# A convolution, attention and expert layer on one core: the second norm, the router and the preparation of the experts' weights rearranged

**Profile.** How to read it: one execution, slowest core, us unless ns; L and a number is a source line. 1 busy time by engine, 2 the same in 40 slices (tenths; PEclk the granted TensorE clock), 3 DMA queues, 4 the chain that set the end, 5 groups by cost and what they waited for, 6 DMA issues and landing times.

```text
span 397.8 us, 5816 instructions
## 1 busy us (share of the span) xinstructions
PE 382.7 (96%) x1902; PEld 301.0 (76%) x1902; DVE 314.1 (79%) x710; ACT 275.4 (69%) x528; POOL 152.9 (38%) x206
## 2 busy tenths in 40 slices
PE   8899999999999999999998999999999999998994
PEld 3678895777888888888886888888877767645772
DVE  2798947688998998898998898899898165657745
ACT  1567666687698888888878888888886201557880
POOL 7400005297355645325514469667400000225015
PEclk9999999999999999999999999999999999999999
DMA  7990000000000000000001900000000000000002
GB/s 270 368 351 10 0 2 0 3 0 0 2 1 0 2 1 2 1 0 2 0 2 38 386 4 1 0 2 2 2 0 0 2 0 2 0 0 1 2 0 105
DMA packets 5263, 15.52 MB, mean 39 GB/s; under 512 B 690, under 2 KB 1906, under 8 KB 4978
## 3 DMA queue, kind: packets, MB, share of 16 engines
q1 hardware_dynamic: 4802, 14.19, 9.8%
q10 hardware_dynamic: 432, 0.97, 0.7%
HBM read 14.08 MB, written 1.08 MB: 38 GB/s over the span
## 4 chain that ended last, share of the span: by engine, by line
PE 81%; DVE 9%; ACT 6%; issue 2%; POOLq 0%; POOL 0%; DVEq 0%; ACTq 0%
PE ps L1186 13%; PE ps L1188 13%; PE ps L1187 13%; PE ps L1280 7%; DVE nmax_all L1668 3%; PE ps L1168 3%; PE ps L919 3%; PE ps L1170 3%; PE ps L1169 3%; PE ps L1062 3%; PE ps L1099 2%; PE ps L1106 2%; PE ps L1028 2%; PE ps L1051 1%; ACT conv_e L892 1%
## 5 line engine op out<-in xcount | busy, mean ns | idle before, releaser
L1668 DVE TENSOR_REDUCE nmax_all<-ps 128x1 f32<-128x1024 f32 x128 | 156.2, 1220 | 18.1 <-PE ps L1188 17.2
L790 ACT ACTIVATE exps<-ps,nmax_all 128x1024 bf16<-128x1024 f32 x128 | 142.6, 1114 | 35.8 <-DVE diag_all L1673 34.7
L1186 PE MATMUL ps<-qT_hi,kT_hi 128*128 128x512 f32 x256 | 103.3, 403 | 0.3 <-ACT exps L790 0.3
L1188 PE MATMUL ps<-qT_hi,kT_lo 128*128 128x512 f32 x256 | 100.8, 394 | 0.0
L1187 PE MATMUL ps<-qT_lo,kT_hi 128*128 128x512 f32 x256 | 100.4, 392 | 0.0
L1188 PEld LDWEIGHTS ps<-qT_hi,kT_lo 128*128 128x128 f32 x256 | 48.1, 188 | 10.8
L1186 PEld LDWEIGHTS ps<-qT_hi,kT_hi 128*128 128x128 f32 x256 | 48.1, 188 | 10.7 <-ACT exps L790 3.1
L1187 PEld LDWEIGHTS ps<-qT_lo,kT_hi 128*128 128x128 f32 x256 | 48.2, 188 | 7.5 <-issue 0.2
L530 POOL CAST qT_hi<-xq 128x341 fp32r<-128x341 f32 (+1 forms) x45 | 21.1, 469 | 83.1 <-ACT xq L772 82.0
L532 POOL TENSOR_TENSOR qT_lo<-xq,qT_hi 128x341 fp32r<-128x341 f32 (+1 forms) x45 | 41.6, 925 | 3.6
L1673 DVE CUSTOM_DVE_ANT_0 diag_junk<-ps,ident 128x128 f32<-128x128 f32 x128 | 35.8, 280 | 0.0
(11 more groups left out here) (234 smaller groups left out, 650.3 us busy)
## 6 DMA issues: line engine op xcount, KB each, us to landing
xs_first<-a_store SPq DMA_DIRECT2D x4, 512.0 KB, 5.5
xs_second<-a_store SPq DMA_DIRECT2D x4, 512.0 KB, 8.4
wqkv<-laid_qkv_weights SPq DMA_DIRECT2D x1, 1536.0 KB, 6.7
wvT<-laid_qkv_weights_T SPq DMA_DIRECT2D x1, 1536.0 KB, 10.1
xq<-laid_x_queries SPq DMA_DIRECT2D x2, 512.0 KB, 6.3
xk<-laid_x_keys SPq DMA_DIRECT2D x2, 512.0 KB, 7.7
x<-in_x SPq DMA_DIRECT2D x1, 1024.0 KB, 13.0
w<-in_L_ffn_W SPq DMA_DIRECT2D x1, 1024.0 KB
```

Source lines behind the costliest of these rows:

```text
L790: a.activation(exps[:, n % 2, :], slot(score_slot(col)), ACT.Exp, bias=nmax_all[:, col:col + 1], accum_out=sum_all[:, col:col + 1]).then_i ...
L1186: mm(tgt, keys_hi, qT_hi[:, u % 2, at], start=True, stop=False)
L1188: last = mm(tgt, keys_lo, qT_hi[:, u % 2, at], start=False, stop=True)
L1668: v.tensor_reduce(nmax_all[:, col:col + 1], slot(place), AX_X, ALU.max, negate=True)\
```

**Starting point.**

| what | value |
|---|---|
| median of 3 runs | 399.25 us (399.21 to 399.42) |
| the profiled execution's own time | 399.49 us |
| its span | 397.8 us, 5816 instructions |
| busy in the span | PE 382.7, DVE 314.1, ACT 275.4, POOL 152.9 us |
| start of the second norm of image 1, first reduction of the router, first hidden product | 341.84, 351.83, 358.92 us |

**Computes.**

```python
    t = t + _L1_ffn_ref(_ln_t(t), ...)            # _ln_t: (v - mean) / sqrt(var + eps) over the 128 values

    # _L1_ffn_ref(x, ...), with 8 experts, K = 2
    logits = jnp.mean(x, axis=1) @ Wr + br        # one row of 8 for each image
    routing_weights = jax.nn.softmax(logits, axis=-1)
    capacity = float(math.ceil(N * CAPACITY_FACTOR / E))
    expected_loads = routing_weights.sum(axis=0) * (N / B)
    scale = jnp.where(expected_loads > capacity, capacity / expected_loads, 1.0)
    routing_weights = jax.nn.softmax(routing_weights * scale, axis=-1)
    top_w, top_i = jax.lax.top_k(rw_tok, K)
    top_w = jax.nn.softmax(top_w, axis=-1)
    h = gelu(x @ W1[e] + b1[e])                   # exact gelu, 128 -> 256
    y = h @ W2[e] + b2[e]                         # 256 -> 128
    out = _layer_norm(sum of top_w * y over the two experts + x, gamma, beta)
```

**Patch.** In the second norm, for image 1: the mean and its subtraction become one product with `centre_w` (identity less 1/128), as the first norm has it. ScalarE squares straight from the bank and VectorE copies the centred values afterwards. Chunks 2 and 3 get a root and a reciprocal each. `add_beta(1)` moves ahead of the squares, the rows for the logits of image 0 and the rounding of all four chunks move behind the roots, the rounding behind the Exp table too. Chunk 3's row for the logits is made by VectorE. TensorE's logits of image 0 move behind the last spread, and many fillers go.

In the router: the greatest values and their indices are taken from the second softmax's input, which has the same order as its output. Pairs of small instructions become one over both images. The bound of the second softmax is the greatest value, found already. The pair's weights are 0.5 -/+ 0.5 tanh(half the difference). The Gelu table is loaded ahead of the tanh.

Ahead of and in the network: GpSimd waits for the indices of one image at a time, copies b1, and makes W2's parts of three of the four pairs (three instructions for a pair, with a product stored at first in the free `diagonal`) and both biases' sums. VectorE makes the pair (0, 0). `hidden` waits for `w1_lo` only at its last two products, `outputs` for `hid_lo` only at its third. TensorE's order is hidden 0, 1, 2, then outputs(n), hidden(n + 3). Elsewhere the diff only puts other semaphores in place of some.

```diff
-        LN_PARTS = [((0,), (1,), (2, 3)), ((0, 1), (2, 3)), ((0, 1), (2,), (3,))]
+        LN_PARTS = [((0,), (1,), (2, 3)), ((0, 1), (2,), (3,)), ((0, 1), (2,), (3,))]
@@ GpSimd
-            pool.wait_ge(idx_ready, 2)
             pool.wait_ge(xs_used, UNITS)
...
+            def first_layer(b, k):
+                n = b * TOPK + k
+                pool.wait_ge(idx_ready, b + 1)
+                e = chosen_at[n] = pool.value_load(top_i[0:1, b, k:k + 1], min_val=0, max_val=E - 1)
+                chosen = w1[:, bass.ds(e, 1), :].rearrange("p o f -> p (o f)")
+                g.tensor_copy(w1_hi[:, b, k, :], chosen).then_inc(w1_ready, 1)
+                g.tensor_copy(b1s[:, b, k, :], b1_all[:, bass.ds(e, 1), :]...).then_inc(b1_ready, 1)
+                pool.wait_ge(w1_ready, 2 * n + 1)
+                g.tensor_tensor(w1_lo[:, b, k, :], chosen, w1_hi[:, b, k, :].bitcast(F32), ALU.subtract)\
+                    .then_inc(w1_ready, 1)
...
+            def second_layer(b, k):
...
+                step(g.tensor_tensor(weighted, chosen, rs_[:, 10 + k, b:b + 1].broadcast_to([P, FF]), ALU.mult))
+                g.tensor_copy(hi_, weighted).then_inc(w2_ready, 1)
+                pool.wait_ge(w2_ready, 2 * n - 1)
+                g.tensor_tensor(lo_, weighted, hi_.bitcast(F32), ALU.subtract).then_inc(w2_ready, 1)
+                pool.wait_ge(w2_ready, 2 * n)
...
+            first_layer(0, 0)
+            first_layer(0, 1)
...
+            second_layer(0, 1)
+            second_bias(0, 0)
+            second_bias(0, 1)
+            sum_biases(0)
+            first_layer(1, 0)
+            first_layer(1, 1)
+            second_layer(1, 0)
+            second_layer(1, 1)
+            second_bias(1, 0)
+            second_bias(1, 1)
+            sum_biases(1)
@@ ScalarE
             add_beta(0)
+            add_beta(1)
+            for c in (2, 3):
+                act.wait_ge(LN[1]["mean"], c + 1)
+                a.activation(squares[:, c * 512:(c + 1) * 512], bank(2 + c), ACT.Square).then_inc(LN[1]["square"], 1)
+            root(1, 1, 0)
             chunk_mean(0)
             chunk_mean(1)
+            root(1, 2, 3)
+            load_table(ACT.Exp)
             round_tokens(0)
-            square(1, 2)
-            square(1, 3)
             round_tokens(1)
-            root(1, 1, 0)
-            load_table(ACT.Exp)
-            add_beta(1)
             chunk_mean(2)
             round_tokens(2)
-            chunk_mean(3)
             round_tokens(3)
...
+            load_table(ACT.Gelu)
             act.wait_ge(r_in, 3)
-            a.activation(rs_[:, 8, :], rs_[:, 7, :], ACT.Exp).then_inc(r_exp, 1)
-            load_table(ACT.Gelu)
+            a.activation(rs_[:, 8, :], rs_[:, 7, :], ACT.Tanh, scale=0.5).then_inc(r_exp, 1)
@@ TensorE
-            keep_warm(2, 4)
+            keep_warm(2, 2)
             pe.wait_ge(t1_ready, 6)
-            channel_means(1, 2, t1, "mean", 4)
-            channel_means(1, 3, t1, "mean", 5)
-            keep_warm(2, 5)
+            centred_product(2, 4, 1, t1)
+            centred_product(3, 5, 1, t1)
             variances(1, 1, 0, 2)
-            variances(1, 1, 0, 3)
-            keep_warm(2, 3)
+            keep_warm(2, 1)
+            variances(1, 2, 3, 3)
...
+            spread(1, 2, 1)
...
+            spread(1, 3, 6)
             logits(0)
             logits(1)
             logit_biases(0)
-            spread(1, 2, 1)
-            spread(1, 3, 3)
-            keep_warm(0, 6)
+            keep_warm(0, 3)
             logits(2)
             logits(3)
             logit_biases(1).then_inc(lg_ps, 1)
             keep_warm(0, 4)
-            for signal, count, times in ((r_exp, 2, 6), (r_in, 2, 4), (r_exp, 4, 4), (idx_ready, 2, 6)):
+            for signal, count, times in ((r_exp, 2, 6), (r_in, 2, 5)):
...
             hidden(0)
             hidden(1)
-            keep_warm(7, 2)
+            hidden(2)
             for n in range(8):
                 outputs(n)
-                if n + 2 < 8:
-                    hidden(n + 2)
+                if n + 3 < 8:
+                    hidden(n + 3)
@@ VectorE
-            centre(1, 2, t1, 4)
-            centre(1, 3, t1, 5)
+            for c in (2, 3):
+                dve.wait_ge(LN[1]["square"], c + 1)
+                v.tensor_copy(centred[:, c * 512:(c + 1) * 512], bank(2 + c)).then_inc(LN[1]["centred"], 1)
...
+            dve.wait_ge(LN[1]["out"], 4)
+            v.tensor_scalar(mbb[:, 3, :], token_w[:, :], mb[:, 3:4], None, ALU.mult).then_inc(mb_last, 1)
...
+            step(v.tensor_tensor(rt[:, 3, :, :], rt[:, 2, :, :], of_images(2).broadcast_to([P, 2, E]), ALU.mult))
             step(v.tensor_tensor(rt[:, 4, 0, :], rt[:, 3, 0, :], rt[:, 3, 1, :], ALU.add))
-            step(v.tensor_scalar(rt[:, 4, 1, :], rt[:, 4, 0, :], float(N // 2), None, ALU.mult))
...
-            softmax_input(rt[:, 5, :, :], 3)
-            softmax_output(4, 6, 7, 4)
             for b in range(2):
-                v.max(rt[:, 8, b, :], rt[:, 7, b, :]).then_inc(dve_step, 1)
+                v.max(rt[:, 8, b, :], rt[:, 5, b, :]).then_inc(dve_step, 1)
...
+            v.tensor_scalar(rs_[:, 3, :], rt[:, 8, :, 0], -1.0, None, ALU.mult).then_inc(r_in, 1)
             for b in range(2):
-                v.max_index(top_i[:, b, :], rt[:, 8, b, :], rt[:, 7, b, :]).then_inc(idx_ready, 1)
+                v.max_index(top_i[:, b, :], rt[:, 8, b, :], rt[:, 5, b, :]).then_inc(idx_ready, 1)
+            dve.wait_ge(idx_ready, 2)
+            first = dve.value_load(top_i[0:1, 0, 0:1], min_val=0, max_val=E - 1)
+            dve.wait_ge(r_exp, 4)
...
-            second_layer(0)
+            v.tensor_scalar(hi_, chosen, rs_[:, 10, 0:1], None, ALU.mult).then_inc(w2_first, 1)
+            dve.wait_ge(w2_first, 1)
+            v.scalar_tensor_tensor(lo_, chosen, rs_[:, 10, 0:1], hi_.bitcast(F32), ALU.mult, ALU.subtract)\
+                .then_inc(w2_first, 1)
...
             hidden_remainder(0)
             hidden_remainder(1)
-            second_layer(1)
```

More of the change, by code:

```diff
@@ L273, in build @@
         vb3_ready, norm_consts = sem("vb3_ready"), sem("norm_consts")
-        vb_ps, vb_sb, vbT_ps, vbT_sb = (sem(n) for n in ("vb_ps", "vb_sb", "vbT_ps", "vbT_sb"))
+        vb_ps, vb_sb, vbT_sb = (sem(n) for n in ("vb_ps", "vb_sb", "vbT_sb"))
         def ln_sems(k):
             return {n: sem(f"ln{k}_{n}") for n in (
-                "mean", "centred", "square", "var", "sqrt", "rstd", "diagonal", "spread", "out")}
+                "mean", "centred", "square", "var", "sqrt", "rstd", "diagonal", "spread", "out") if (k, n) != (2, "mean")}
         LN = [ln_sems(k) for k in range(3)]
@@ L1083, in channel_means, with centred_product @@
                     .then_inc(LN[k][name], 1)
[L1085 to L1088 removed]
+            def centred_product(c, n, k=0, source=x1):
+                mm(bank(n), centre_w[:, :], source[:, c * 512:(c + 1) * 512], start=True, stop=True)\
+                    .then_inc(LN[k]["mean"], 1)
             def variances(k, part, n, c):
@@ L1360, in hidden @@
                     mm(tgt, w1_hi[:, b, k, of], xn_lo[:, at], start=False, stop=False)
-                    mm(tgt, w1_lo[:, b, k, of], xn_hi[:, at], start=False, stop=True).then_inc(h_ps, 1)
+                pe.wait_ge(w1_ready, 2 * (b * TOPK + k) + 2)
+                for f in range(FC):
+                    of = slice(f * P, (f + 1) * P)
+                    mm(bank(2 * (n % 2) + f), w1_lo[:, b, k, of], xn_hi[:, at], start=False, stop=True).then_inc(h_ps, 1)
             def outputs(n):
```

139 lines of the change are left out of this document (65 added, 74 removed).

**Outcome.** The kernel now needs 1.2% less time.

| what | before | after |
|---|---|---|
| median of the runs | 399.23 us (399.19 to 399.42) | 394.43 us (394.35 to 394.55) |
| ratio | 1 | 0.988, 95% interval 0.9868 to 0.9891 |
| the profiled execution: own time, span | 399.49, 397.8 us | 394.35, 392.6 us |

A forecast was written before the change was run, and what follows sets the result against it. Bound: step latency in norm and router, TensorE's product count and order in the network. Norm 2.2, router 3.0 and network 1.7 make 6.95 us off span 397.80, giving 390.85, or 392.3 us as the runs' median; range 391.0 to 394.9.

The forecast's parts named there:

- rival 1: Whole kernel: as forecast, spread 391.2 to 393.4 us, with waits and covers moving it either way; chance 0.62.
- Norm stage: Second layer norm up to the router's first reduction: reduction at 349.6 instead of 351.83, 2.2 us gained.
- Router: Reduction to first hidden product: 3.0 us gained, 1.9 of index latency and 1.1 of GpSimd's waits and W1's low part.
- the cover is 0.7 us: Ahead of W1's work: GpSimd through with the tokens' low parts at 352.5, needed at 353.2; only excess is on the path.
- rival 4: Router: tokens' low parts or index search come later, by a shared port or slower semaphore; 393.2 to 394.4 us, chance 0.08.
- First hidden product and GELU: Start of the hidden products: first product at 353.7 against 358.92, first GELU at 355.2 against 359.98.
- Network: Expert products: TensorE's queue full from hidden(2), last rounding at 376.1 against 383.05; order and W2 preparation give 1.7 us.
- Tail: After the last rounding: as before, the Sqrt load is last before residual(3), 2.98 us after that rounding's start; no gain.
- rival 2: Pair's weights in the router: tanh forces two table loads, first GELU 1.9 us later, 394.2 us; chance 0.11.
- rival 3: Network: GpSimd is the bound, a wait for W2 or W1 replaces VectorE's; 393.5 to 394.5 us, chance 0.12.
- high sum: GpSimd's weight preparation with two-input instructions at up to 1.25 us: 2 us spare before TensorE asks, so no cost.
- rival 5: Router to network: TensorE's clock falls as 11 of 22 fillers go; 403 us with half the products, 410 with all; chance 0.07.

The follow-up runs named there:

- norm alone: The kernel before with only the norm stage of the change: 398.56 us, ratio 0.9982.
- router alone: The kernel before with only the router of the change, b1 and all of W2 staying on VectorE: 398.21 us, ratio 0.9985.

**Why the prediction was right, and where it was off.**

The time lies 2.1 us above the forecast and inside its range; direction and mechanism held, the size was too large. It lies outside the spread of the forecast itself (rival 1, 391.2 to 393.4, at 0.62). The range held by the room that it had for rivals 2 to 4, and one of them, at 0.08, is what came. Step by step, with the two profiled executions' shift of 0.43 taken out:

- **Norm stage:** 1.91 against 2.2. Squares, copies, roots and diagonals came as written: the last diagonal's end at 346.14 is 346.57 on the clock of before, against 346.5. The 0.3 was lost in TensorE's queue behind it: the spreads ended 0.2 later and the logits of image 0 took 0.76, not 0.65.
- **Router:** my sum of what goes and comes was right, which the kernel with the low parts late shows: 3.72 from reduction to cast, against 3.7. In it two errors of 0.1 cancel: image 0's index was there 2.69 behind the reduction rather than 2.8, and the cast 1.03 behind the index rather than 0.92. The step that failed is the move of the tokens' roundings and low parts. I asked only when GpSimd would be free (352.5 against 353.2, "the cover is 0.7 us"), and it was free in time (352.26). I didn't ask what the run holds back on VectorE while it lasts. Two instructions costed at 0.2, and worth 0.17 when nothing holds them, took 0.52 and 1.18: 0.35 + 1.01 = 1.36 us, with the low parts that now end 2.8 into the router rather than 1.4. This is **rival 4**, at 0.08, "by a shared port", 0.8 to 2 us, 393.2 to 394.4, but not with the sign that I gave for it: the cast didn't start straight behind a low part, GpSimd had been idle for 2.32 by then. The shared port delayed the index and not GpSimd. The rows stood in front of me: I used 0.72 against 1.25 to price GpSimd's lateness, and read the 0.52 of the earlier trace rows as what two scalings cost.
- **First hidden product and GELU:** 0.45 and 1.54 behind the cast and the product, against 0.4 and 1.5. Right.
- **Network:** 21.30 against 20.9. Hidden(2) started 2.07 behind the GELU (forecast 2.0); from there to the end of outputs(5) 17.90 rather than 17.6; the last roundings 0.08 and 1.33 behind that end. The queue's count was right, at 0.3 too little: two products, behind a wait and behind a variance, took 0.31 instead of 0.23, and the last one's end lies 0.16 behind the start of the next, which the sum left out. Of the 1.77 gained the order gives 0.7, and W2 of image 1 on GpSimd 0.14; the remaining 0.9 is left for what comes off VectorE for image 0, for W1's late low part and for the products with `hid_lo` that moved to third place; these weren't separated.
- **Tail:** as before, 14.73 against 14.75, with 2.97 from last rounding to residual against 2.98.
- **Tanh (rival 2):** false; no load beside it. The page "ScalarE: Activation LUTs" of the Trainium skill, section "Table sets: the hidden batching unit", doesn't name tanh in gelu's set; the trace has tanh behind the Gelu load at 0.19 us without another, and the trace decides.
- **GpSimd as the bound (rival 3):** false. The three instructions of its first W2 pair took 0.66, 0.47 and 1.06, and none of the others more than 1.06, under the 1.25 of my high sum; no product waited for GpSimd behind the first.
- **Clock (rival 5):** full in every stretch of the changed kernel, but closer than I put it. I looked between the last filler and hidden(2); the hole is 1.63 us ahead of the last fillers, made by the same waits. And the price was far too high: I let the low clock last for half or all of 96 products, and where it fell it lasted for eight at most and cost 0.9 to 1.1 us up to the first GELU. The sum for half of them was wrong too: 48 x 0.19 above 392.3 is 401.4, not 403.

"SBUF — State Buffer" in the Trainium skill, section "SBUF: two separate sides", gives the rule that would have found it: the pair of ports that VectorE and GpSimd share is locked by an instruction as a whole, and the loser is blocked until it is through. I had cited it for GpSimd's durations alone. The runs agree: in the router the held instructions end 0.02 to 0.04 us behind the end of a GpSimd instruction, with fewer low parts and with more. The page names two kinds of VectorE instruction, with two SBUF inputs or in a mode that uses both ports; TENSOR_SCALAR was held here too, and no trace shows its mode.

**What to carry to other kernels.**

When work of an engine is moved in time, its new neighbours on the shared port are priced as well as its own due time: here an instruction of 0.17 us on the critical path took 1.18, because it waited for one of GpSimd's that is off it and takes 1.24. A stage of short dependent instructions is where GpSimd's large two-input work must not lie, and a duration that stands out in it (0.52 among 0.17) is a wait to be read, not a price to be used. Before an edit that brings one engine's step forward, look at what it then runs beside: moving the last residual alone brought nothing, moving it with both engines' diagonals, and some fillers, brought 0.5 us.

**What the runs showed of the hardware.**

- TENSOR_TENSOR and TENSOR_SCALAR of VectorE on 8 or 16 values in SBUF waited for the end of the GpSimd subtraction under way (0.38, 0.52, 1.18, 1.07, and 1.73 for a pair); the reciprocals beside them took their 0.17 to 0.20, and the reduction from PSUM 0.17.
- The same idle time of TensorE, 1.63 us ahead of five fillers, left the granted clock full in the profiled runs of the changed kernel, of TensorE's old order, of the Gelu load behind the tanh and of the earlier residual. In those of two other kernels (W2 of image 1 on VectorE, 1.63; W2's low product left out, 1.64) it fell to its lower level at 355.7 and 355.4, with the first hidden products. Idle times of 2.52 and 5.60 us brought it down too; 1.84 ahead of 14 fillers (norm alone) and 2.12 ahead of outputs(0) (router alone) left it full. It was full again by 360, and each fall cost 0.9 to 1.1 us up to the first GELU. What decides at 1.63 stays open.
- Tanh ran from the Exp table and from the Gelu table, 0.19 to 0.20 us each, with no load.
